# Probabilities times values in two groups of four chunks, with three score banks and two maxima banks, in a two-layer attention kernel

## What was changed

The groups become two of four chunks, after chunks 3 and 7; the first holds the last chunk of the head before. One bank goes from the maxima to the scores. Projections are cut into shares that are spread over several chunks. The inverse of the denominators, the product and the split of a head's output are moved behind the new groups, the group-norm steps and the low parts of the normalized input are moved later, and the evacuation of the second half of k comes one chunk sooner, at chunk 6. In chunks 0 and 4 the score is issued ahead of the maxima score. In the last two heads GpSimd does all the adds (5 and 3 where VectorE did 6 and 4), all four last output projections come after the last probabilities, and the separate ScalarE and GpSimd path for one output piece is gone.

```diff
@@ -44,8 +44,9 @@
 PARTS = 3 * D
 SHIFT = PARTS
 SUMS = [6, 6, 6, 4, 7, 7, 7, 7]
-LAST_SUMS = [6, 6, 6, 5, 6, 5, 6, 4]
-MAXBANKS = 3
+LAST_SUMS = [6, 6, 6, 5, 6, 5, 5, 3]
+MAXBANKS = 2
+SCOREBANKS = 3
...
 EARLY_AT = {
-    0: ((3, 6), (4, 0), (4, 1, 0), (4, 1, 1)),
-    1: ((4, 2), (4, 2), (4, 3, 0), (4, 3, 1)),
-    2: ((4, 4), (4, 6), (4, 7, 0), (4, 7, 1)),
-    3: ((5, 0), (5, 0), (5, 1, 0), (5, 1, 1)),
-    4: ((5, 2), (5, 4), (5, 5, 0)),
-    5: ((5, 6), (5, 6), (5, 7, 0)),
-    6: ((6, 0), (6, 2), (6, 3, 0)),
-    7: ((6, 4), (6, 4), (6, 5, 0)),
-    8: ((6, 6), (7, 0), (7, 1, 0), (7, 1, 1)),
-    9: ((7, 2), (7, 4), (7, 5, 0), (7, 5, 1)),
+    0: (((4, 0), (4, 1), (4, 2)), (4, 3, 0), (4, 3, 1)),
+    1: (((4, 4), (4, 5), (4, 6)), (4, 7, 0), (4, 7, 1)),
+    2: (((5, 0), (5, 1), (5, 2)), (5, 3, 0), (5, 3, 1)),
+    3: (((5, 4), (5, 5)), (5, 6, 0), (5, 6, 1)),
+    4: (((6, 0),), (6, 1, 0)),
+    5: (((6, 2),), (6, 3, 0)),
+    6: (((6, 4),), (6, 5, 0)),
+    7: (((6, 6),), (6, 7, 0)),
+    8: (((7, 0), (7, 1), (7, 2)), (7, 3, 0), (7, 3, 1)),
+    9: (((7, 4), (7, 5), (7, 6)), (7, 7, 0), (7, 7, 1)),
 }
 LATE_AT = {
-    10: ((0, 0), (0, 0), (0, 1, 0), (0, 1, 1)),
-    11: ((0, 2), (0, 4), (0, 5, 0), (0, 5, 1)),
+    10: (((0, 0), (0, 1), (0, 2)), (0, 3, 0), (0, 3, 1)),
+    11: (((0, 4), (0, 5), (0, 6)), (0, 7, 0), (0, 7, 1)),
 }
 OUT_AT = {
-    0: ((1, 0), (1, 2), (1, 3, 0)),
-    1: ((1, 4), (1, 4), (1, 5, 0)),
-    2: ((1, 6), (1, 6), (1, 7, 0)),
-    3: ((2, 0), (2, 0), (2, 1, 0)),
+    0: (((1, 1), (1, 2)), (1, 3, 1)),
+    1: (((1, 4), (1, 5), (1, 6)), (1, 7, 1)),
+    2: (((2, 0), (2, 1), (2, 2)), (2, 3, 1)),
+    3: (((2, 4), (2, 5)), (2, 6, 0)),
 }


-
-STATS_AT = {0: (1, 3, 1), 1: (1, 5, 1), 2: (1, 7, 1), 3: (2, 1, 1)}
-AGGREGATE_AT, MEAN_AT, DEVIATION_AT, SECOND_AT = (2, 2, 0), (2, 3), (2, 4, 0), (2, 4, 0)
-VARIANCE_AT, VAR_AT = (2, 5), (2, 6, 0)
-ROOT_BEFORE = (2, 5)
+STATS_AT = {0: (1, 4, 0), 1: (2, 0, 0), 2: (2, 4, 0), 3: (2, 6, 1)}
+AGGREGATE_AT, MEAN_AT, DEVIATION_AT, SECOND_AT = (2, 7, 0), (3, 0), (3, 0, 1), (3, 0, 1)
+VARIANCE_AT, VAR_AT = (3, 1), (3, 1, 1)
+ROOT_BEFORE = (3, 1)


 NORMED = [(t, u) for u in range(HALVES) for t in range(CT)]
-NORMED_AT = [((3, 0, 0), (3, 1, 0)), ((3, 1, 1), (3, 2, 0)),
-             ((3, 3, 0), (3, 4, 0)), ((3, 5, 0), (3, 6, 0))]
-LOW_AFTER = [(3, 1), (3, 2), (3, 3), (3, 4)]
-
-
-AV_AT = {1: (-2, -1), 3: (0, 1), 5: (2, 3), 7: (4, 5)}
-LEFT = 2
-FIRST_TRANSPOSE_AT = 5
-DEN_AT, TRANSPOSE_AT, EVAC_MAX_AT, INVERT_AT, NORMALIZE_AT = 3, 2, (2, 1), [(4, 0), (5, 0)], (5, 1)
-HIGH_OUT_AT, LOW_OUT_AT = (6, 0), (6, 1)
+NORMED_AT = [((3, 3, 0), (3, 3, 1)), ((3, 4, 1), (3, 5, 1)),
+             ((3, 6, 1), (3, 7, 0)), ((3, 7, 1), (4, 0, 1))]
+LOW_AFTER = [(3, 4), (3, 4), (4, 1), (4, 1)]
+
+
+AV_AT = {3: (-1, 0, 1, 2), 7: (3, 4, 5, 6)}
+LEFT = 1
+SCORE_FIRST = (0, 4)
+FIRST_TRANSPOSE_AT = 4
+DEN_AT, TRANSPOSE_AT, EVAC_MAX_AT = 3, 2, (2, 1)
+
+
+FINISH_SOON = {"invert": [(0, (4, 0)), (0, (5, 0))], "product": [(0, (5, 1))], "high": [(0, (6, 0))], "low": [(0, (6, 1))]}
+FINISH_LATER = {"invert": [(0, (7, 1)), (0, (7, 1))], "product": [(1, (0, 1))], "high": [(1, (1, 0))], "low": [(1, (1, 1))]}
 FIRST_WARM_UP, WARM_UP = 13, 14
 FILLS = {19: 2, 20: 5}
+LAST_SCORES = UNITS * (HEADS * ITERS - 2)
 LAST_ORDER = [0, 2, 1, 3]
-EARLY_PIECE, EARLY_PIECE_AT = 0, (HEADS - 1, 2)
-EVAC_PIECE = 2
...
 def at_step(table, part, where):

-    return [k for k, steps in table.items() if steps[part] == where]
+    return [k for k, steps in table.items() if steps[part:part + 1] == (where,)]
+
+
+def finishing(what, first, last, h, where):
+
+
+    found = []
+    for back in (2, 1):
+        later, dens_in = back - 1, h - (back - 1)
+        if first and dens_in < 1:
+            continue
+        soon = dens_in == 0 or (last and dens_in == HEADS - 1)
+        found += [(back, n) for n, at in enumerate((FINISH_SOON if soon else FINISH_LATER)[what])
+                  if at == (later, where)]
+    return found
+
+
+def shares(table, where):
+
+    return [(k, n, len(steps[0])) for k, steps in table.items() for n, at in enumerate(steps[0]) if at == where]
...
-        score_t = [bank(f"score_t{u}") for u in range(HALVES)]
+        score_t = [bank(f"score_t{r}") for r in range(SCOREBANKS)]
         score_q = [bank(f"score_q{r}") for r in range(MAXBANKS)]
         acc = [bank(f"acc{p}") for p in range(2)]
...
         def max_bank(i, h):


-            if i == 0 and h == 0:
+            if i == 0 and h <= 1:
                 return misc[0:CHUNKS, 0:P]
-            return acc[h % 2][0:CHUNKS, TQ:TQ + P]
+            return acc[(h + 1) % 2][0:CHUNKS, TQ:TQ + P]

         def last_bank(k):

-            return [score_q[2], score_t[1], score_q[0], score_q[1]][k]
+            return [*score_t, score_q[1]][k]

         def score_bank(i, h, c, u):

-            return score_q[u] if no_maxima(i, h) and c % 2 else score_t[u]
+            s = UNITS * (HEADS * i + h) + HALVES * c + u
+            if s < LAST_SCORES:
+                return score_t[s % SCOREBANKS]
+            return [*(score_t[(LAST_SCORES + r) % SCOREBANKS] for r in range(SCOREBANKS)), score_q[0]][(s - LAST_SCORES) % 4]
...
-            def add_probs(h, a):
-
-                n = HEADS * (ITERS - 1) + h
-                total = psums[:, h % 2, :]
-                if a == 1:
-
-                    wait(dve, den_mm, n - 1)
-                dve.wait_ge(exp_done, UNITS * n + HALVES * (a + 1))
-                wait(dve, *sum_ready(ITERS - 1, h, a - 1))
-                nc.vector.tensor_tensor(total, probs[:, 0, :] if a == 1 else total, probs[:, a, :],
-                                        ALU.add).then_inc(last_sum, 1)
...
-                            if h > 0 or not first:
-                                done = (i, h - 1) if h > 0 else (i - 1, HEADS - 1)
-                                inverts = [(3, 0), (3, 0)] if no_maxima(i, h) else INVERT_AT
-                                for a in [a for a, at in enumerate(inverts) if at == (c, u)]:
-                                    invert_half(*done, a)
-                                if (c, u) == ((3, 0) if no_maxima(i, h) else NORMALIZE_AT):
-                                    product(*done)
-                                if (c, u) == LOW_OUT_AT:
-                                    head_out_low(*done)
-                            for k in [k for k in LATE_AT if LATE_AT[k][3] == here]:
+                            for k in at_step(LATE_AT, 2, here):
                                 split(i, k, i // IMAGES)
                             if not last:
-                                for k in [k for k, steps in EARLY_AT.items() if steps[3:] == (here,)]:
+                                for k in at_step(EARLY_AT, 2, here):
                                     split(i + 1, k, (i + 1) // IMAGES)
-                            if no_maxima(i, h) and u == 1:
-                                if 1 <= c <= sums_of(h, last):
-                                    add_probs(h, c)
+                            for back, a in finishing("invert", first, last, h, (c, u)):
+                                invert_half(*head_before(i, h, back), a)
+                            for back, _ in finishing("product", first, last, h, (c, u)):
+                                product(*head_before(i, h, back))
+                            for back, _ in finishing("low", first, last, h, (c, u)):
+                                head_out_low(*head_before(i, h, back))
...
-                start = UNITS * (HEADS * ITERS - 2)
-                if no_maxima(i, h) and UNITS * n + HALVES * c == start + HALVES:
+                s = UNITS * n + HALVES * c + u
+                if s == LAST_SCORES + 3:

                     pe.wait_ge(max_red, UNITS * HEADS * ITERS)
                 else:

-                    back = 2 if no_maxima(i, h) and UNITS * n + HALVES * c > start else 1
-                    wait(pe, exp_done, UNITS * n + HALVES * (c - back) + u + 1)
+                    wait(pe, exp_done, s - (4 if s > LAST_SCORES + 3 else SCOREBANKS) + 1)
                 nc.tensor.matmul(score_bank(i, h, c, u)[:, :], k_stack[0:SHIFT + 1, slot, P * c:P * c + P],
                                  q_stack[0:SHIFT + 1, slot, HALF * u:HALF * u + HALF],
...
+                if m >= 3:
+                    pe.wait_ge(head_done, m - 2)
                 nc.tensor.transpose(max_bank(i, h), neg_max[:, h % 2, :], idn[:, :]).then_inc(max_tr, 1)
...
+                    if not (n == 0):
+                        pe.wait_ge(max_evac, HEADS * ITERS if n == HEADS * ITERS - 1 else n + 2)
...
-            def products(where, w_parts, x_parts, start, stop, w_moves=False):
+            def products(where, w_parts, x_parts, first, at_end, share, w_moves=False):
+

                 pairs = [(w_parts[0], x_parts[0])] if len(w_parts) == 1 else [
                     (w_parts[a].bitcast(F32R), x_parts[b].bitcast(F32R)) for a, b in ((0, 0), (0, 1), (1, 0))]
+                mm = None
```

(177 more changed lines are left out.)

31 lines of the change are left out of this document (8 added, 23 removed).

## The computation

```python
h = group_norm(x)                                   # 32 groups
q, k, v = W_q @ h + b_q, W_k @ h + b_k, W_v @ h + b_v
for head in range(8):                               # 32 channels each
    s = q[head].T @ k[head] / sqrt(32)              # 1024 x 1024
    p = softmax(s, axis=-1)
    o[head] = p @ v[head].T
x = x + W_p @ o + b_p
```

## Where the time went without the edit

| | before |
|---|---|
| median of 3 runs | 578.52 us |
| the profiled execution | 577.68 us, span 575.9 us |
| TensorE (PE) matmuls busy | 551.5 us, 96% |
| VectorE (DVE) busy | 461.3 us, 80% |
| ScalarE (ACT) busy | 345.6 us, 60% |
| GpSimd (POOL) busy | 473.0 us, 82% |
| adds of probabilities on GpSimd | 184, mean 2385 ns |
| maxima on VectorE | 512, mean 677 ns |
| exponentials from score_t on ScalarE | 496, mean 598 ns |
| granted TensorE clock | 0.998 |

### Profiler output for the unedited kernel

How to read it: one execution, slowest core, us unless ns; L and a number is a source line. 1 busy time by engine, 2 the same in 40 slices (tenths; PEclk the granted TensorE clock), 3 DMA queues, 4 the chain that set the end, 5 groups by cost and what they waited for, 6 DMA issues and landing times.

```text
span 575.9 us, 11307 instructions
## 1 busy us (share of the span) xinstructions
PE 551.5 (96%) x4182; PEld 341.4 (59%) x4182; DVE 461.3 (80%) x797; ACT 345.6 (60%) x668; POOL 473.0 (82%) x231
## 2 busy tenths in 40 slices
PE   8999898999999999999999999999999999999996
PEld 7865454667656564566766565466665666555454
DVE  5789987887787897778778898778778778887786
ACT  4526557756665556756666555866666555665772
POOL 3608888899999998989999998988999999989600
PEclk9999999999999999999999999999999999999999
DMA  8450133322244322223332422332223432432002
GB/s 301 98 124 18 38 74 75 75 46 55 53 106 111 75 55 64 46 59 75 75 74 82 98 54 64 74 74 63 58 43 96 111 74 57 91 107 61 20 20 92
DMA packets 23878, 43.74 MB, mean 76 GB/s; under 512 B 5968, under 2 KB 14416, under 8 KB 23824
## 3 DMA queue, kind: packets, MB, share of 16 engines
q1 hardware_dynamic: 23728, 42.89, 31.4%
q10 hardware_dynamic: 96, 0.13, 0.1%
HBM read 4.33 MB, written 2.10 MB: 11 GB/s over the span
## 4 chain that ended last, share of the span: by engine, by line
PE 72%; DVE 14%; POOL 6%; ACT 3%; issue 2%; DMA 1%; DVEq 0%; ACTq 0%; POOLq 0%
PE score_q L991 19%; PE acc L1017 18%; PE score_t L971 15%; PE misc L1045 10%; DVE max_part L716 7%; POOL psums L549 6%; PE acc L1034 4%; DVE rden L736 4%; ACT probs L655 2%; PE acc L1045 1%; ACT xn_hi L607 1%; DVE qk L835 1%; PE score_q L971 1%; DVE acc L744 1%; DMA xs<-in_x 1%
## 5 line engine op out<-in xcount | busy, mean ns | idle before, releaser
L716 DVE TENSOR_REDUCE max_part<-score_q 128x1 f32<-128x512 f32 x512 | 329.5, 677 | 93.2 <-PE score_q L991 92.6
L655 ACT ACTIVATE probs<-score_t 128x512 f32<-128x512 f32 x496 | 280.0, 598 | 191.2 <-PE score_t L971 188.2
L549 POOL TENSOR_TENSOR psums<-psums,probs 128x1024 f32<-128x1024 f32 x154 | 367.2, 2385 | 20.8 <-ACT probs L655 0.7
L991 PE MATMUL score_q<-k_stack,q_stack 96*128 96x512 f32 x512 | 218.9, 432 | 10.2 <-DVE max_part L716 9.3
L971 PE MATMUL score_t<-q_stack,k_stack 97*128 97x512 f32 x496 | 201.6, 408 | 5.3 <-ACT probs L655 5.2
L991 PEld LDWEIGHTS score_q<-k_stack,q_stack 96*128 96x128 f32 x512 | 96.1, 189 | 86.0 <-DVE max_part L716 35.5
L1017 PE MATMUL acc<-probs,v_now 128*32 128x256 f32 x2048 | 137.2, 385 | 0.0
L971 PEld LDWEIGHTS score_t<-q_stack,k_stack 97*128 97x128 f32 x496 | 93.9, 189 | 38.8 <-ACT probs L655 25.8
L549 POOL TENSOR_TENSOR psums<-probs 128x1024 f32<-128x1024 f32 x30 | 71.6, 2385 | 31.5 <-ACT probs L655 29.1
L1017 PEld LDWEIGHTS acc<-probs,v_now 128*32 128x32 f32 x2048 | 53.5, 109 | 63.9 <-issue 38.3
L736 DVE RECIPROCAL rden<-acc 128x128 f32<-128x128 f32 x62 | 58.5, 946 | 1.8 <-PE acc L1034 1.8
(11 more groups left out here) (138 smaller groups left out, 415.1 us busy)
## 6 DMA issues: line engine op xcount, KB each, us to landing
q_stack<-qk_hi SPq DMA_DIRECT2D x62, 128.0 KB, 2.3
k_stack<-qk_hi SPq DMA_DIRECT2D x62, 128.0 KB, 2.4
attn<-head_out SPq DMA_DIRECT2D x124, 64.0 KB, 2.0
q_stack<-qk SPq DMA_DIRECT2D x31, 128.0 KB, 2.4
k_stack<-qk SPq DMA_DIRECT2D x31, 128.0 KB, 2.4
v_now<-v_next SPq DMA_DIRECT2D x6, 512.0 KB, 3.1
xs<-in_x SPq DMA_DIRECT2D x4, 512.0 KB, 6.2
out<-xs SPq DMA_DIRECT2D x8, 256.0 KB, 2.3
```

The lines of the kernel that those rows point to most:

```text
L549: nc.gpsimd.tensor_tensor(total, probs[:, 0, :] if a == 1 else total, probs[:, a, :], ALU.add).then_inc(sum_done, 1)
L655: nc.scalar.activation(probs[:, c, HALF * u:HALF * u + HALF], score_bank(i, h, c, u)[:, :], ACT.Exp, scale=SCALE).then_inc(exp_done, 1)
L716: nc.vector.tensor_reduce(max_part[:, h % 2, piece:piece + 1], score_q[(UNITS * h + k) % MAXBANKS][:, :], AX_X, ALU.max, negate=True).then ...
L991: nc.tensor.matmul(score_q[g % MAXBANKS][:, :], q_stack[0:PARTS, slot, P * c:P * c + P], k_stack[0:PARTS, slot, HALF * u:HALF * u + HALF], ...
```

## Measured

The edit cost 4.7% of the run time.

The kernel became slower: 605.25 us, the median of 4 runs (604.44 to 608.05), against 579.37 us for the kernel before beside it, a ratio of 1.047 (95% interval 1.043 to 1.051). The profiled execution took 605.84 us, its span 604.1 us.

The account below looks back on a forecast made before the run. The prediction took TensorE (busy 96%) and GpSimd's back-to-back adds to bound the loop together. From 578.5 us it took 5 us of GpSimd's idle time and 1 us in the last iteration: 572.5 us, range 565 to 582 us.

Parts of the forecast that it names:

- two groups fewer per head free TensorE: Probabilities times values: a group costs at least 0.2 us beyond its matmuls; at least 12 us freed, mostly off the path.
- GpSimd sets the pace in the heads with projections: First three iterations: seven adds per head stay, need 17.5 us at 2.5 us each, and GpSimd already paces there.
- what a faster TensorE can win is GpSimd's idle time: First three iterations: about 3 us idle in each, perhaps 9 us together, of which 5 us gain was expected.
- The last iteration: Nearly even: eight adds return to GpSimd against 0.4 us per head saved on TensorE; 1 us gain taken.
- The rival that the prediction named: Maxima between groups: VectorE paces with two banks, 0.5 us per head over 31 heads, 588 us; chance of slower 0.20.

## Looking back

### Why the prediction was wrong

The prediction was 572.5 us (565 to 582) with 0.62 for faster; the kernel took 605.25 us, 4.7% more than before.

**The main cause is the maxima bank that was given to the scores.** With that bank given back to the maxima, so three for them and two for the scores, and all else as changed, the kernel took 585.3 us, 20.0 of the lost 26 to 28 us less. With one maxima bank taken from the kernel before and nothing else changed, it took 606.6 us, 29 us more. Maxima scores go from TensorE through a bank to VectorE. During a group of probabilities times values TensorE makes no maxima scores, and VectorE lives on the banks that are full. With two of them it ran dry (3.00 us in one group of the first iteration), and afterwards TensorE, whose program alternates maxima scores and scores, waited for a free bank and held up the exponentials as well. VectorE's waits for maxima scores fell by 8.9 us with the bank put back (106.9 to 98.0) and the busy time of its maxima by 7.7 us (332.5 to 324.8). ScalarE's wait for scores was 188.2 us before, 216.1 us after, and 188.1 us with the bank put back.

**The step that two groups fewer per head free TensorE** was right in direction: the groups kept TensorE busy for 127.9 us, against 137.2 us before. With three maxima banks in the changed kernel, two groups instead of four measured 585.3 against 588.8 us; with two maxima banks 605.3 against 628.6 us. That the 12 us or more of freed TensorE would mostly not reach the end fits the 3.5 us. The 23.3 us have another reason, which the prediction did not see. Each group is one more occasion to run out of full banks (VectorE waited 106.9 us with two groups, 133.0 us with four), so fewer groups are what keeps the loss of the bank from being larger still.

**The step that GpSimd sets the pace in the heads with projections** held: six adds take 15.03 us in a row before and after.

**The step that failed** is "what a faster TensorE can win is GpSimd's idle time", with 5 us of gain. The sum took the exchange between TensorE and VectorE as it was before and let only TensorE get faster: it has no term for the bank that the maxima lost, which cost 20.0 us in the changed kernel. It read GpSimd's idle time from the second and third iterations, while the first lost the most, 12.0 of the 28.2 us by which the span grew. GpSimd's idle time grew instead: 4.64 and 5.01 us at the second and third head of the first iteration against 0.93 and 1.88 us before, and 3.6 to 3.9 us before the root of the group norm against 1.0 to 1.1 us. The heads that GpSimd did not pace became paced by VectorE and TensorE waiting for each other.

**The last iteration**, taken as 1 us better, lost 6 us (127.0 against 121.0 us); with the maxima bank put back it took 120.3 us. So the adds moved back to GpSimd did no visible harm.

**The rival that the prediction named,** VectorE as the pacer with two banks, was the true mechanism in the main, at a chance of 0.20 for slower. It said that VectorE would pass 0.5 us per head on; 20.0 us over 31 heads are 0.64 us. Its 588 us fell 17 us short: about 6 us of gain under it that was not there, 31 x 0.14 = 4 us of size, and 7.8 us of loss that stay with the third maxima bank put back. It also blamed the longer group, and that part did not hold: with the groups left short, the kernel before lost 29 us to the missing bank.

**What stays open.** With three maxima banks the changed kernel is still 1.3% (7.8 us) above before, most of it in the first iteration (144.3 against 138.4 us). The later group norm was tried as its cause: put back with the output projections, it made the kernel 13.4 us slower. Long groups that leave even three banks empty (a wait of 2.50 us at the group where two banks gave 3.00 us) are a candidate that was not isolated. The granted clock is another. In the first iteration it was 0.96 with three maxima banks and 1.00 before, and an estimate from these figures gives at most 0.04 x 144.3 = 5.8 us of TensorE's time, as much as this iteration is longer. No run tells whether the clock cost this time or the waits that went with it did.

The lower granted clock of the changed kernel (0.979 against 0.998) does not carry the main loss: the kernel with the bank put back had 0.979 too and was 20 us faster, and the kernel before with one maxima bank less took 606.6 us at 0.988.

### What to carry to other kernels

Before a bank is taken from a rotation of PSUM banks between two engines, compare the stretches in which the producer does other work with banks times the consumer's duration (here 2 x 0.65 us against groups of 1 to 2.7 us), and count how often they come. A bank pays even where the rotation still doesn't cover the stretch: with three maxima banks VectorE waited 2.50 us at a long group, and yet the kernel was 20 us faster. An engine that is busy 80% of the time can become the pacer without one instruction more. When two changes are bundled because one is meant to allow the other, measure the four combinations: here two groups instead of four were a gain with two maxima banks and with three (23.3 and 3.5 us), and the bank taken from the maxima was a loss with two groups and with four (20.0 and 39.8 us).

### What the runs showed of the hardware

In the changed kernel the granted clock fell after stretches in which TensorE waited often, and the next group took longer. Stretches of the changed kernel in the first iteration; the columns are the stretch, its length, the busy us and instructions of TensorE, its weight loads, VectorE, ScalarE and GpSimd, then granted clock, DMA share and GB/s.

```profile
82.00:84.00 2.00, 1.41 (x5) 0.49 (x3) 1.68 (x4) 1.23 (x3) 0.00 (x0) 1.00 0.00 0
84.00:86.00 2.00, 1.47 (x5) 0.73 (x6) 2.00 (x5) 1.41 (x3) 0.16 (x1) 1.00 0.00 0
86.00:88.00 2.00, 1.93 (x6) 1.21 (x7) 1.85 (x4) 1.42 (x4) 2.00 (x1) 0.75 0.00 0
88.00:90.00 2.00, 2.00 (x18) 0.66 (x21) 0.87 (x2) 1.10 (x2) 1.86 (x2) 0.50 0.32 70
90.00:92.00 2.00, 2.00 (x40) 1.00 (x32) 0.00 (x0) 0.00 (x0) 1.86 (x2) 0.90 0.63 133
```

The group of that stretch and VectorE's first maximum behind it (start us, us, operation, idle ahead of it):

```profile
88.66 2.77 PE L1006 MATMUL acc<-probs,v_now 128*32 128x256 f32 x32
...
93.06 0.69 DVE L721 TENSOR_REDUCE max_part<-score_q 128x1 f32<-128x512 f32 x1 [4.04 <-PE score_q L976]
```

TensorE was busy 1.41 and 1.47 of 2 us while it waited for VectorE; then the clock fell from 1.00 to 0.50, the lower level, 1.2 GHz. The group and the sums of denominators that came next took 3.56 us, from 88.66 to 92.22, where the same work took 2.73 us at full clock one head earlier, from 68.40 to 71.13, and VectorE's wait behind it was 4.04 us instead of 3.00 us. A fall did not follow each time: TensorE was busy 1.62 and 1.53 of 2 us from 92 to 96 us, and the clock stayed at 1.00 until 104 us.

A maximum over 512 columns does not have one duration: 0.61 us in a run of nine with three maxima banks (5.45 us), 0.67 us in runs of six with two (3.99 us). Why the runs are slower with two banks was not isolated.
